# Fused MLA attention and ternary FFN block: TensorE transposes in the latents and output stages, one output weight block a step, attention's |w| chunks on GpSimd's queue

### What is the reference?

```python
def layer(x):                      # x: (8, 2048, 2048) f32
    x = x + attn(layernorm(x))
    return x + ffn(layernorm(x))

def attn(x):                       # 16 heads, Dn = 128, Dr = 64
    kv = rmsnorm(x @ w_dkv, g_kv)                      # 512 latents
    k_nope = heads(kv @ w_uknope); v = heads(kv @ w_uv)
    k_rope = rope(x @ w_ukrope)                        # shared by the heads
    q = heads(rmsnorm(x @ w_dq, g_q) @ w_uq); q_nope, q_rope = q[..., :128], rope(q[..., 128:])
    s = (q_nope @ k_nope.T + q_rope @ k_rope.T) / sqrt(192)
    return merge(softmax(causal(s)) @ v) @ w_o

def quantize(w):                   # ternary weights
    return clip(round(w / (mean(abs(w)) + 1e-8)), -1, 1)

def ffn(x):                        # hidden size 5632
    return (sigmoid(x @ quantize(w1).T) * (x @ quantize(w2).T)) @ quantize(w3).T
```

### What does the change do?

Latents: the DMA transpose of `lt` becomes 16 TensorE transposes into two PSUM banks, copied to `xT` half by ScalarE and half by VectorE; tiles 0 and 1 share the quarters of `wlat` as they land; no chunk is summed in this stage, and cos, sin and the head weights are issued later. Attention: its 90 chunks are issued by GpSimd; q slots come in steps 0 to 3 of a head and k slots in 4 to 7; the blocks of `wo` are issued one at a time over heads 12 to 15. Output: `ot` and the FFN's input come from TensorE transposes (32 a step) with copies on ScalarE and VectorE, the product has one set of four PSUM banks where it had two, and 90 chunks, 6 a step, are summed here (56, 4 a step, before). The FFN keeps 84.

```diff
-ABS_LAT = 2
-ABS_OUT = 4
+ABS_OUT = 6
@@ sync
-                e.dma_start_transpose(
-                    xT[t % 3][:, :].rearrange("p (a b) -> p a b", b=128),
-                    lt[t % 2][:, :]).then_inc(s_xT[t % 3], 16)
...
-                for c in ATT_ABS.get(s + 2, []):
-                    gload(c)
...
-                if s >= 123 and s <= 125:
-                    otrans(s - 123)
...
-                if n + 3 < NT:
-                    otrans(n + 3)
-                for c in out_c[4 * n:4 * n + 4]:
+                t = TILES[n]
+                for c in out_c[ABS_OUT * n:ABS_OUT * n + ABS_OUT]:
                     gload(c)
...
-                e.wait_ge(s_on, n + 1)
-                e.dma_start_transpose(
-                    BB[:, t * 2048:(t + 1) * 2048]
-                    .rearrange("p (a b) -> p a b", b=128),
-                    lo[n % 2][:, :]).then_inc(s_bb[n % 2], 16)
@@ gpsimd
+            e.wait_ge(s_lat, 1)
             wrload(0)
             whload(0)
...
+            def gload(s):
+                for c in ATT_ABS.get(s, []):
+                    if c >= 2:
+                        e.wait_ge(s_ga, c - 1)
+                    e.dma_start(gb[c % 2][:, :], chunk_src(c)
+                                ).then_inc(s_gp[c % 2], 16)
...
-            for k in range(6, 14):
+            for k in range(8, KC):
+                e.wait_ge(s_sC, 120 + k - 8)
+                if k == 10:
+                    e.wait_ge(s_sa, SA[("k", 15, 3)])
+                    e.wait_ge(s_sd2, SD[("v", 15, 3)])
+                if k == 14:
+                    e.wait_ge(s_qr, 64)
                 woload(k)
@@ tensor
+            def xtrans(t):
+                e.wait_ge(s_nm, t + 1)
+                for hf in range(2):
...
+                    pb = ps[:, PP + 512 * hf:PP + 512 * hf + 512].bitcast(BF16)
+                    for k in range(8):
+                        kc = 8 * hf + k
+                        ins = e.transpose(
+                            pb[:, k * 128:(k + 1) * 128],
+                            lt[t % 2][:, kc * 128:(kc + 1) * 128],
+                            idn_sb[:, :])
+                    ins.then_inc(s_xp, 1)
...
+            for q in range(4):
+                e.wait_ge(s_wl[q], 16)
+                for t in range(2):
+                    latents(t, 4 * q, 4 * q + 4)
+            xtrans(2)
+            for t in range(2, NT):
+                if t + 1 < NT:
+                    xtrans(t + 1)
+                e.wait_ge(s_xa, t + 1)
+                e.wait_ge(s_xv, t + 1)
+                e.wait_ge(s_tok, t - 1)
+                latents(t, 0, KC)
...
                 for q in range(4):
-                    if n >= 2:
-                        e.wait_ge(s_ad, 4 * (n - 2) + q + 1)
+                    if n >= 1:
+                        e.wait_ge(s_ad, 4 * (n - 1) + q + 1)
                     for kc in range(KC):
                         ins = e.matmul(
-                            ps[:, o0 + q * 512:o0 + (q + 1) * 512],
+                            ps[:, q * 512:(q + 1) * 512],
                             ot[n % 3][:, kc * 128:(kc + 1) * 128],
...
+                    if q == 0 and 1 <= n and n + 1 < NT:
+                        if n == 1:
+                            e.wait_ge(s_eC, NS)
+                        e.wait_ge(s_oe, 121 + (n + 1) // 2)
+                        for hf in range(2):
+                            half_transpose(BB, TILES[n + 1] * 2048, hf,
+                                           4 + hf).then_inc(s_tt, 1)
+                    if q == 2 and n >= 1:
+                        ln_transpose(n - 1)
@@ scalar, output stage
             for n in range(NT):
+                chunks = OUT_ABS.get(n, [])
+                if 1 <= n and n + 1 < NT:
+                    e.wait_ge(s_tt, 4 + 2 * n)
+                    e.activation(ot[(n + 1) % 3][:, 1024:2048],
+                                 ps[:, 5 * 512:6 * 512].bitcast(BF16), AF.Copy
+                                 ).then_inc(s_ta, 1)
+                for c in chunks[:3]:
+                    absum(c)
+                if n >= 1:
+                    ln_evac(n - 1)
+                for c in chunks[3:]:
+                    absum(c)
                 e.wait_ge(s_ob, n + 1)
...
-                for c in OUT_ABS.get(n, []):
-                    absum(c)
```

More of the change, by code:

```diff
@@ L37, in _chunk_schedule @@
     lat, att, out = {}, {}, {}
-    for t in range(NT):
-        lat[t] = list(range(c, c + ABS_LAT))
-        c += ABS_LAT
     for s in range(NS):
-        h, i = divmod(s, 8)
-        if h < 15 and i in (1, 2, 3, 5, 6, 7):
+        if s < 120 and s % 8 not in (0, 4):
             att[s] = [c]
             c += 1
-    for n in range(14):
+    for n in range(15):
         out[n] = list(range(c, c + ABS_OUT))
@@ L80, in _a_slot @@
         return None
-    return ("q" if i % 2 == 0 else "k", h + 1, i // 2)
+    return ("q" if i < 4 else "k", h + 1, i % 4)
 def _slot_counts():
@@ L241, in build @@
     s_x = [sem(f"x{i}") for i in range(3)]
-    s_xT = [sem(f"xT{i}") for i in range(3)]
+    s_xp, s_xa, s_xv = sem("xp"), sem("xT_act"), sem("xT_dve")
     s_L = [sem(f"L{i}") for i in range(4)]
@@ L251, in build @@
     s_ga = sem("ga")
+    s_gp = [sem(f"gp{i}") for i in range(2)]
+    n_att = sum(len(x) for x in ATT_ABS.values())
     s_sa, s_sd2 = sem("slot_act"), sem("slot_dve")
@@ L261, in build @@
     s_xo = [sem(f"xo{i}") for i in range(4)]
-    s_ot = [sem(f"ot{i}") for i in range(3)]
+    s_tt, s_ta, s_tv = sem("ot_pe"), sem("ot_act"), sem("ot_dve")
     s_wp, s_ad, s_ob = sem("wp"), sem("ad"), sem("ob")
@@ L265, in build @@
     s_xw = [sem(f"xw{i}") for i in range(4)]
-    s_bb = [sem(f"bb{i}") for i in range(2)]
+    s_lt, s_la, s_lv = sem("ln_pe"), sem("ln_act"), sem("ln_dve")
     def chunk_src(c):
@@ L299, in _ @@
                 xload(t)
-            e.dma_start(cos_sb[:, :], qc_hbm.ap()).then_inc(s_cs, 16)
-            e.dma_start(sin_sb[:, :], qs_hbm.ap()).then_inc(s_cs, 16)
-            for c in LAT_ABS[0]:
-                gload(c)
             for t in range(NT):
-                e.wait_ge(s_nm, t + 1)
-                if t >= 3:
-                    e.wait_ge(s_lat, t - 2)
-                e.dma_start_transpose(
-                    xT[t % 3][:, :].rearrange("p (a b) -> p a b", b=128),
-                    lt[t % 2][:, :]).then_inc(s_xT[t % 3], 16)
                 if t + 3 < NT:
                     xload(t + 3)
+                if t == 2:
+                    e.dma_start(cos_sb[:, :], qc_hbm.ap()).then_inc(s_cs, 16)
+                    e.dma_start(sin_sb[:, :], qs_hbm.ap()).then_inc(s_cs, 16)
                 if t >= 2:
                     ltrans(t - 2)
-                if t + 1 < NT:
-                    for c in LAT_ABS[t + 1]:
-                        gload(c)
             ltrans(NT - 2)
             ltrans(NT - 1)
[L321 to L328, removed]
-                e.dma_start_transpose(
-                    ot[n % 3][:, :].rearrange("p (a b) -> p a b", b=128),
-                    BB[:, t * 2048:(t + 1) * 2048]
-                ).then_inc(s_ot[n % 3], 16)
             def xoload(n):
@@ L355, in _ @@
                     xoload(1)
-                if s == 123:
-                    e.wait_ge(s_sa, SA[("k", 15, 3)])
-                    e.wait_ge(s_sd2, SD[("v", 15, 3)])
-                if s >= 123 and s <= 125:
-                    otrans(s - 123)
             xoload(2)
@@ L365, in _ @@
                 gload(c)
-            out_c = [c for n in range(14) for c in OUT_ABS[n]][2:]
+            out_c = [c for n in range(15) for c in OUT_ABS[n]][2:]
             for n in range(NT):
-                if n + 3 < NT:
-                    otrans(n + 3)
-                for c in out_c[4 * n:4 * n + 4]:
+                t = TILES[n]
+                for c in out_c[ABS_OUT * n:ABS_OUT * n + ABS_OUT]:
                     gload(c)
-                t = TILES[n]
                 e.wait_ge(s_ad, 4 * (n + 1))
@@ L377, in _ @@
                     xoload(n + 3)
-                e.wait_ge(s_on, n + 1)
-                e.dma_start_transpose(
-                    BB[:, t * 2048:(t + 1) * 2048]
-                    .rearrange("p (a b) -> p a b", b=128),
-                    lo[n % 2][:, :]).then_inc(s_bb[n % 2], 16)
             for i in range(4):
                 e.wait_ge(s_xw[i], 64)
-            for i in range(2):
-                e.wait_ge(s_bb[i], 128)
         @blk.gpsimd
@@ L443, in _ @@
             qassemble(0)
+            gload(0)
+            gload(1)
             for h in range(H):
+                gload(8 * h + 2)
                 if h + 2 < H:
@@ L455, in _ @@
                     rope(_b_slot(h, 0))
+                    gload(8 * h + 3)
                     if h % 4 != 3:
                         qassemble(h + 1)
+                    gload(8 * h + 4)
+                    gload(8 * h + 5)
                     rope(_b_slot(h, 2))
@@ L460, in _ @@
                         qassemble(h + 1)
[L461 to L475, removed]
```

(153 more changed lines are left out.)

### What does the profiler show before the change?

One profiled execution on the slowest core, in us unless ns is written; L12 is line 12 of the kernel. 1 busy time (PEld: TensorE's weight loads), 2 busy tenths in 40 slices (PEclk: granted clock), 3 DMA queues, 4 the chain that ended last, 5 costly groups with the idle time before them and its releaser, 6 DMA issues.

```text
span 3309.0 us, 42022 instructions; the slowest of 8 cores (3267.4 to 3309.0 us)
## 1 busy us (share of the span) xinstructions
PE 2921.1 (88%) x15746; PEld 1370.8 (41%) x15746; DVE 1146.2 (35%) x1679; ACT 1199.9 (36%) x1336; POOL 257.2 (8%) x302
## 2 busy tenths in 40 slices
PE   1797988889784978599999979999999999999999
PEld 0343444445342433243444434444444444444444
DVE  2554777777562332234444423222100000000010
ACT  0334666666562222165555547555300000000000
POOL 0002222122210000000000000111100000000110
PEclk9778999999897987699999999999999999999999
DMA  9995999999999888999989998888632222222442
GB/s 198 250 219 99 179 174 182 179 173 179 186 164 169 223 236 222 243 293 291 291 280 290 293 219 287 279 279 276 228 102 76 76 76 76 77 77 76 127 143 86
DMA packets 520774, 626.54 MB, mean 189 GB/s; under 512 B 415856, under 2 KB 415856, under 8 KB 496768
## 3 DMA queue, kind: packets, MB, share of 16 engines
q1 hardware_dynamic: 504512, 570.04, 65.0%
q0 software_dynamic: 16064, 53.82, 7.4%
HBM read 440.01 MB, written 102.76 MB: 164 GB/s over the span
## 4 chain that ended last, share of the span: by engine, by line
PE 40%; DMA 11%; issue 3%; ACT 2%; DVE 1%; SPq 1%; POOL 0%; ACTq 0%; DVEq 0%; POOLq 0%
PE ps L1231 22%; PE ps L1253 18%; DMA stg<-w_p 11%; ACT Bs L1134 2%; DVE gpart L1171 1%; SPq L1051 0%; SPq L1064 0%; ACT wq L1130 0%; DVE wq L1153 0%; POOL y L1107 0%; ACT L1130 0%; DVE BB L1164 0%; DVEq L1152 0%; ACTq L1124 0%; SPq L1057 0%
## 5 line engine op out<-in xcount | busy, mean ns | idle before, releaser
L1231 PE MATMUL ps<-BB,wq 128*128 128x512 bf16 x5632 | 1236.2, 383 | 58.0 <-DVE wq L1153 58.0
L1231 PEld LDWEIGHTS ps<-BB,wq 128*128 128x128 bf16 x5632 | 553.6, 99 | 740.2 <-issue 91.9
L1253 PE MATMUL ps<-wq,h_sb 128*128 128x512 bf16 x2816 | 608.1, 379 | 0.0
L1253 PEld LDWEIGHTS ps<-wq,h_sb 128*128 128x128 bf16 x2816 | 275.5, 98 | 332.2
L1130 ACT ACTIVATE wq<-stg,tcol 128x2048 bf16<-128x2048 f32 x132 | 264.2, 2001 | 389.5 <-DMA stg<-w_p 259.0
L1153 DVE TENSOR_TENSOR wq<-wq,Bs 128x2048 bf16<-128x2048 bf16 x132 | 161.8, 1226 | 632.7 <-ACT Bs L1134 632.7
L673 ACT ACTIVATE gb<-gb 128x1024 f32<-128x1024 f32 x178 | 189.1, 1062 | 335.7 <-DMA gb<-w_p 333.7
L658 PE MATMUL ps<-wo,ot 128*128 128x512 bf16 x1024 | 261.6, 425 | 51.4 <-DMA ot<-BB 50.5
L1119 ACT ACTIVATE dump<-ps 128x1024 f32<-128x1024 f32 x88 | 89.2, 1014 | 595.5 <-PE ps L1231 595.5
L1147 DVE TENSOR_TENSOR h_sb<-dump,ps 128x1024 bf16<-128x1024 f32 x88 | 107.1, 1217 | 557.9 <-PE ps L1231 557.9
L1134 ACT ACTIVATE Bs<-stg,tcol 128x2048 bf16<-128x2048 f32 x132 | 262.2, 1987 | 0.0
(11 more groups left out here) (81 smaller groups left out, 2047.1 us busy)
## 6 DMA issues: line engine op xcount, KB each, us to landing
gb<-w_p SPq DMA_DIRECT2D x264, 512.0 KB, 6.1
stg<-w_p SPq DMA_DIRECT2D x132, 1024.0 KB, 11.0
w1qT<-wq SPq DMA_DIRECT2D x44, 512.0 KB, 9.1
w2qT<-wq SPq DMA_DIRECT2D x44, 512.0 KB, 9.8
w3qT<-wq SPq DMA_DIRECT2D x44, 512.0 KB, 9.2
wq<-w1qT SPq DMA_DIRECT2D x44, 512.0 KB, 3.3
wq<-w2qT SPq DMA_DIRECT2D x44, 512.0 KB, 3.3
wq<-w3qT SPq DMA_DIRECT2D x44, 512.0 KB, 3.4
```

Source lines behind the costliest of these rows:

```text
L1231: ins = e.matmul(px(m, c)[:, hf * 512:(hf + 1) * 512] .rearrange("p (a b) -> p a b", b=128), w[:, kc * 128:(kc + 1) * 128], BT[:, t0 // 12 ...
L1253: ins = e.matmul(pu(tl), h_sb[:, c * FT + tl * 128: c * FT + (tl + 1) * 128], w[:, ci * 512:(ci + 1) * 512], start=(c == 0), stop=(c == HC ...
```

### What were the times without the change?

| what | before |
| --- | --- |
| time, median of 3 runs | 3301.01 us (3292.03 to 3402.42) |
| the profiled execution's own time, and its span (slowest core, core 0) | 3310.53 us, 3309.0 us |
| spans of the 8 cores | 3267.4 to 3309.0 us |
| busy: TensorE, VectorE, ScalarE, GpSimd | 2921.1, 1146.2, 1199.9, 257.2 us |
| first and last start of the latents' matmuls | 72.2 and 256.1 us |
| first and last start of the output stage's matmuls | 1060.7 and 1376.4 us |
| first load of an FFN weight block in the chain that ended last | 1400.15 us |
| TensorE busy in 0 to 60, 60 to 120, 1000 to 1050 us | 0.00, 36.68, 18.21 us |
| TensorE busy and granted clock, 120 to 180 us | 50.90 us, 0.74 |
| TensorE busy and granted clock, 1200 to 1250 us | 37.37 us, 0.79 |
| ScalarE's |w| sum of one chunk | 1.06 us |

### What was predicted before the run?

Where the change acts, TensorE was taken to wait for DMA transposes, not to be the limit. Savings of 50 + 28 + 10 + 12 + 6 + 4 = 110 us gave 3190 us, range 3125 to 3262 us.

### What happened to the run time?

The kernel now needs 3.0% more time.

The change makes the kernel slower: ratio 1.0296, 95% interval 1.0243 to 1.0348, some 97 us. Times of kernels from here on are medians of the executions in which no die ran at a lower clock: 3389.79 us for the changed kernel (five of seven, 3385.82 to 3404.34 us; 3718.93 and 3709.55 us are left out). The profiled execution took 3404.34 us itself; its slowest core, now core 3, spans 3402.8 us.

The account below looks back on a forecast made before the run.

Parts of the forecast that it names:

- the transposes no longer queue behind chunks: Attention proper: of 80.0 us of PT waits 41 us remain there; moving chunks out of the transposes' queue saves 10 us.
- both share the same DMA engines: Attention proper: transposes and chunks still use the same DMA engines, so only 10 us is taken off.
- loading wo in single blocks: End of attention: wo in single blocks saves most of the long PT waits (up to 29.5 us each), 28 us.
- 12 us faster at 20 us a step: Output stage: about 20 us a step, close to the present 20.3 us; 12 us taken off.
- three round trips: Output step: six chunks through two buffers, each trip 5.4 us landing and 1.3 us summing, about 20 us.
- what was forecast, 36 us: Output stage: 512 TensorE transposes add 36 us, 2.2 us a step.
- The strongest way to the other side: Output: ScalarE sums chunks and makes ot; chunks landing in 11 us make 37 us steps, 270 us more, kernel about 3470 us.
- waits for xT that go: Latents: TensorE's 86.5 us idle for xT goes, while 256 transposes add 18 us; part of the 50 us saving.
- a loop of 10 us a tile: Latents: loop from VectorE's normalization through transposes and copies back spans about 10 us a tile, against 11.5 before.
- forecast 6 and 4 us: Hand-over to the FFN 6 us faster; FFN's first pass, bound by weight loads, perhaps 4 us from two chunks fewer.
- no transpose has to land there: Hand-over to the FFN: no DMA transpose has to land, saving 6 us.

### Why was the prediction wrong?

The prediction was 3190 us, faster by 110 us; the kernel became about 97 us slower. The main cause is where the |w| chunks went, the 512 KB loads whose sums ScalarE makes. Out of the queue of attention's transposes they cost attention about 80 us, and six of them a step cost the output stage about 97 us. With both undone and everything else of the change kept, the kernel took 3243.40 us, 1.5% less than before by the ratio. Point by point:

**Attention, forecast 10 us faster because "the transposes no longer queue behind chunks": 71 us slower.** This step failed, and its sign. `P` goes to `PT` by a DMA transpose, and the product with v waits for it. Being in the same queue was not what made these transposes late; it was what kept the chunks from getting between them. On the sync engine a chunk was issued only behind a whole transpose, and followed it. From GpSimd's queue its transfer starts at any point of a transpose, which then lands after 6.4 us in the median on core 0, not 5.7, and TensorE waited 124 us for PT (median of the cores), not 82. Issued from the sync engine again, with the rest of the change kept, the transposes landed after 5.5 us, TensorE waited 60 us and attention took 766 us instead of 846; issued from ScalarE it stayed at 845 us, landing after 6.5 us.

The traces show the same in single transposes. In heads 0 to 11, on all cores, take those that had no other transfer in flight when they were issued and one chunk issued before they landed. With the chunks on the sync engine again that chunk was issued 2 to 4 us after the transpose, and the transpose landed after 4.4 us (median of 35). With the change a chunk issued 1 to 2 us after it made it land after 6.3 us (18 cases; 6.0 us in 21 cases from ScalarE), and one issued 2 to 4 us after it left it at 4.6 us (31 cases). In the kernel before with attention's chunks moved to GpSimd it was 6.0 us (28 cases) and 4.5 us (43). So what the common queue gave was the order: no chunk started in the first 2 us of a transpose. These are few of the transposes; most overlap more transfers than one.

The Trainium skill's page "DMA: Bandwidth & Descriptors", section "Queues, rings and completion order", says that each DMA engine goes round-robin over the queues that have work, packet by packet. The landings in three arrangements agree with it; the turns themselves no run here shows. The prediction did say that both share the same DMA engines, and used it only to make the gain small. It also had no term for the clock: the mean granted clock of attention on core 3 fell from 0.94 to 0.88, and 43 of the 104 us lost there are TensorE's longer busy time. No run changed the clock without the waits, so what it costs by itself is open.

**End of attention, forecast 28 us faster by loading wo in single blocks: nothing, then a loss.** With the chunks on the sync engine the last four heads and the way to the first output matmul took 215 us with the new loads and 214 us with the old (medians). On core 0 the longest wait for PT there fell from 29.5 to 11.9 us, but the stretch itself only from 219 to 213 us; on five cores it got shorter, on three longer. Where the rest went was not followed. With the chunks in a queue of their own as well, it took 245 us. Which of the other edits makes these two together dear was not tried.

**Output stage, forecast 12 us faster at 20 us a step: 62 us slower at 23.6 us.** The term was right in kind (six chunks through two buffers are three round trips, and ScalarE does them) and too small. The step before was 19.7 us (315.7 us in 16 steps), not 20.3, so that even the 20 us forecast left nothing to gain. And the prediction didn't see that the change puts the layernorm's transpose into TensorE's own program, so that a late ScalarE now stops TensorE. One step of the kernel after, core 3, from its timeline (start, duration, engine and line; in brackets the idle time before and what ended it); L825 is the square root, L1052 and L1060 the layernorm, L603 the transpose that waits for it, L721 a sum:

```profile
1268.90 0.28 ACT L825 ACTIVATE stat<-stat,cst 128x1 f32<-128x1 f32 x1
...
1269.28 0.16 DVE L1052 RECIPROCAL stat<-stat 128x1 f32<-128x1 f32 x1 [11.19 <-ACT stat L825]
1269.49 0.38 SPq L339 DMA_DIRECT2D x_new<-xo  x1
...
1269.96 0.38 SPq L312 DMA_DIRECT2D xo<-x  x1
...
1271.23 1.86 PE L603 MATMUL ps<-idn_sb,lo 128*128 128x128 bf16 x16 [5.58 <-DVE lo L1060]
...
1274.66 1.06 ACT L721 ACTIVATE gb<-gb 128x1024 f32<-128x1024 f32 x1 [3.07 <-DMA gb<-w_p]
...
1281.97 1.06 ACT L721 ACTIVATE gb<-gb 128x1024 f32<-128x1024 f32 x1 [6.16 <-DMA gb<-w_p]
...
1287.94 1.06 ACT L721 ACTIVATE gb<-gb 128x1024 f32<-128x1024 f32 x1 [2.88 <-DMA gb<-w_p]
...
1291.98 1.06 ACT L721 ACTIVATE gb<-gb 128x1024 f32<-128x1024 f32 x1 [2.89 <-DMA gb<-w_p]
...
1293.03 0.28 ACT L825 ACTIVATE stat<-stat,cst 128x1 f32<-128x1 f32 x1
...
1293.41 0.16 DVE L1052 RECIPROCAL stat<-stat 128x1 f32<-128x1 f32 x1 [11.71 <-ACT stat L825]
...
1295.36 1.87 PE L603 MATMUL ps<-idn_sb,lo 128*128 128x128 bf16 x16 [6.10 <-DVE lo L1060]
```

From square root to square root 24.1 us pass, and ScalarE, in program order, reaches the second only after its sixth sum. The statistics had long been there (VectorE has been idle for 11.71 us), so the layernorm, the transpose and TensorE wait for loads that they don't need. The forecast took three equal round trips; one of them is longer. The sync engine issues the store of x_new and the load of xo, 1 MB each, ahead of a step's six chunks, and the first chunk behind them landed after 10.2 us, a chunk behind another chunk after 5.5 us (medians over the cores, whole kernel); here it was waited for 6.16 us. Before the change ScalarE waited as long for chunks (222.0 us on core 3) and VectorE as long for the square root (177.6 us), but the rows went to the FFN by a DMA and TensorE didn't wait for them in this stage; its own waits there were 65.5 us for ot.

With four chunks a step and everything else of the output stage kept, the stage took 279.6 us: 97.5 us less than with six and 35 us less than before. TensorE's transposes cost about what was forecast, 36 us: 42.7 us busy in this stage on core 3, and 33.1 us with four chunks, where the mean granted clock was 0.97 and not 0.86. That the clock falls behind these waits can be seen in the step above: it is granted at 0.5 (1.2 GHz) from 1269.1 to 1275.9 us, which begins within the 5.58 us that TensorE waited, and at 1.0 (2.4 GHz) from there to 1293.0 us. Four chunks in place of six take away loads, sums and the delay of the square root at once; moving the square root ahead of the sums, six chunks kept, was not tried.

The strongest way to the other side that the prediction named, chunks holding up ScalarE and so the step, is the one that came, at 23.6 us a step and not 37. Its condition, chunks landing in 11 us, did not: they landed in 5.8 us in the median.

**Latents, forecast 50 us faster: 27 us.** The forecast had two parts: waits for xT that go, and a loop of 10 us a tile where it had read 11.5. The loop gave nothing. Its 11.5 us are core 0's, whose loop took 184 us at a granted clock of 0.79; the median core took 172.0 us before (10.8 us a tile, 0.92 on core 3) and 174.2 us after. The list of waits of before, core 3, 72 to 242 us, shows why there was little to gain (total, times, longest):

```profile
PE ps L552 <- DMA xT<-lt: 87.3, 8, 71.5
```

71.5 of 87.3 us are the one wait before the first tile, of which loads of x and wlat are a part; in the loop there were 16 us to gain, and the new transposes keep TensorE busy for 20.5 us. What came is the start: the first matmul starts at 43.7 us and not 72.3 (medians).

**Hand-over and FFN, forecast 6 and 4 us: 14 and 5 us.** The hand-over was 23 to 25 us in all six kernels in which TensorE transposes the FFN's input and 38 to 39 us in both in which a DMA does, so the reason given, that no transpose has to land there, fits. The 5 us of the FFN show nothing: with 84 chunks there it took 1873 to 1890 us in the median of the cores, with 86 chunks 1875 to 1891 us.

### What carries over to other kernels?

In this kernel a DMA that a matmul waits for was sheltered by standing in the same queue ahead of background loads; moved to another queue, GpSimd's or ScalarE's, the loads ran beside it. Background work on an engine in program order must not stand ahead of the small instruction that the next stage waits for: count its round trips per step, with all that stands in the same queue, and put that beside the step. Before an idle sum is taken as a gain, look at its longest single wait. And before one core's loop time is taken as the kernel's, look at the other cores and their granted clock.

### What did the runs show of the hardware?

- A DMA transpose that ran alone or with one chunk issued behind it in its own queue landed after 4.4 to 4.5 us. A chunk issued 1 to 2 us after it from another queue made it 6.0 to 6.3 us.
- The busy share of the DMA engines didn't tell of this: in attention, core 3, it was 0.98 before and 0.90 after, with nearly the same bytes moved in a longer time, and the transposes landed later all the same.
- Whether GpSimd or ScalarE issued the chunks made no difference that these runs show: attention 846 and 845 us. The Trainium skill fits that (page "DMA: Bandwidth & Descriptors", section "Issuing engines are not separate DMA queues": DMAs started by either run on the same 16 DMA engines and interleave); that leaving the transposes' queue costs 80 us here is this case's number.
- Sixteen TensorE transposes of 128x128 bf16 took 1.06 us in the output stage at a granted clock of 1.0 (2.4 GHz), and 1.86 us at 0.5 (1.2 GHz), just after a wait of 5.58 us.
